# Four of sixteen eigenvalue sweeps moved from the expert layer to the routing stage before it

## What was changed

The bisection beside the experts runs two passes with six sweeps each in place of eight. Each of the four groups of the routing stage gets one sweep, dealt out in pieces by `beside`: one before each of the four scalings, twelve before the bias, two behind each of the five steps of the choice (before the wait for that step), eight behind the choice, and what is left behind `inverse`. The number of sweeps is the same.

```diff
-BESIDE_FFN = ((2, 8),)
+BESIDE_FFN = ((2, 6),)
...
-            def first_of(eq, one, width, peak, source, small):
+            def first_of(eq, one, width, peak, source, small, beside):
...
-                small(v.tensor_reduce(M16[:, peak, :], source, AX.X, ALU.max))
-                small(v.tensor_tensor(eq, source, spread(M16[:, peak, :]), ALU.is_ge))
-                small(v.tensor_tensor(eq, eq, iota, ALU.mult))
-                small(v.tensor_reduce(M16[:, 5, :], eq, AX.X, ALU.min))
-                small(v.tensor_tensor(one, spread(M16[:, 5, :]), iota, ALU.is_equal))
+                def settled(ins):
+                    n = small.made(ins)
+                    beside(2)
+                    small.wait(n)
+
+                settled(v.tensor_reduce(M16[:, peak, :], source, AX.X, ALU.max))
+                settled(v.tensor_tensor(eq, source, spread(M16[:, peak, :]), ALU.is_ge))
+                settled(v.tensor_tensor(eq, eq, iota, ALU.mult))
+                settled(v.tensor_reduce(M16[:, 5, :], eq, AX.X, ALU.min))
+                settled(v.tensor_tensor(one, spread(M16[:, 5, :]), iota, ALU.is_equal))
...
-            def logits(g):
+            def logits(g, beside):
                 for u in range(GROUP):
+                    beside(1)
                     at("f0", "spread", g, u)
                     v.tensor_tensor(NX[:, u, :], CX[:, u, :], PS[:, 4 + u, :], ALU.mult).then_inc(S["f0", "norm"], 1)
+                beside(12)
                 dve.wait_ge(S["f0", "lg"], g + 1)
...
+            def one_sweep():
+                lc = Chain(dve, leaf_v)
+                lc.restart()
+                steps = leaf_sweeps(lc, 1)
+
+                def beside(pieces):
+                    for _ in range(pieces):
+                        next(steps, None)
+
+                def rest():
+                    for _ in steps:
+                        pass
+
+                return beside, rest
...
             with dve.Fori(0, NT // GROUP - 1) as g:
                 dve.sem_clear(S["f0", "small"])
-                logits(g)
+                beside, rest = one_sweep()
+                logits(g, beside)
                 centre("f0", g + 1)
-                choice(g)
+                choice(g, beside)
+                beside(8)
                 inverse(g + 1)
+                rest()
                 dve.wait_ge(S["f0", "kept"], g * GROUP + GROUP)
             dve.sem_clear(S["f0", "small"])
-            logits(NT // GROUP - 1)
-            choice(NT // GROUP - 1)
+            beside, rest = one_sweep()
+            logits(NT // GROUP - 1, beside)
+            choice(NT // GROUP - 1, beside)
+            rest()
             dve.wait_ge(S["f0", "kept"], NT)
```

More of the change, by code:

```diff
@@ L972, in logits, with choice @@
                  .then_inc(S["f0", "lgs"], 1)
-            def choice(g):
+            def choice(g, beside):
                 dve.wait_ge(S["f0", "lgs"], g + 1)
-                first_of(EQ0[:, :, :], ONE0[:, :, :], E0, 0, LG[:, :, :], Chain(dve, S["f0", "small"]))
+                first_of(EQ0[:, :, :], ONE0[:, :, :], E0, 0, LG[:, :, :], Chain(dve, S["f0", "small"]), beside)
                 v.nop().then_inc(S["f0", "oh"], 1)
+            def one_sweep():
[9 more added lines that the diff above has]
+                return beside, rest
             centre("f0", 0)
```

## The program it belongs to

```python
x = x + _L0_gnn_ref(_layernorm(x), adj, ...)      # two graph products, then LSTMs
x = x + _L0_ffn_ref(_layernorm(x), ...)           # 32 experts, top 1
x = x + _L1_gnn_ref(_layernorm(x), adj, ...)      # needs U
x = x + _L1_ffn_ref(_layernorm(x), ...)           # 8 experts, top 2

# _L0_ffn_ref
logits = xf @ router_w.T + router_b
idx = jnp.argmax(logits, axis=-1)
h = relu(einsum('nd,ndh->nh', xf, W1[idx]) + b1[idx])
out = relu(einsum('nh,nhd->nd', h, W2[idx]) + b2[idx])

# _L1_gnn_ref
L = jnp.diag(deg) - A
_, U = jnp.linalg.eigh(d_inv_sqrt[:, None] * L * d_inv_sqrt[None, :])
```

## Where the time went without the edit

| what | before |
|---|---|
| median of 3 runs | 1684.16 us (1683.94 to 1686.73) |
| the profiled execution | 1684.07 us, span 1682.3 us |
| PE busy, share of the span | 1341.3 us, 80% |
| DVE busy, share of the span | 1230.4 us, 73% |
| mean granted PE clock | 0.848 |
| 780 to 800 us (routing): PE, DVE busy; PE clock | 17.82, 7.68 us; 0.83 |
| 900 to 1000 us (experts): PE, DVE busy; PE clock | 100.00, 89.99 us; 1.00 |

### Its profile

One profiled execution on the slowest core, in us unless ns is written; L12 is line 12 of the kernel. 1 busy time (PEld: TensorE's weight loads), 2 busy tenths in 40 slices (PEclk: granted clock), 3 DMA queues, 4 the chain that ended last, 5 costly groups with the idle time before them and its releaser, 6 DMA issues.

```text
span 1682.3 us, 20665 instructions
## 1 busy us (share of the span) xinstructions
PE 1341.3 (80%) x4980; PEld 836.6 (50%) x4980; DVE 1230.4 (73%) x6115; ACT 662.1 (39%) x1252; POOL 378.8 (23%) x401
## 2 busy tenths in 40 slices
PE   3777767478868778989899999997888349999960
PEld 2555656233335443457633333335777238888850
DVE  5777777798989997534699898683666528888864
ACT  0121111265334333532233333332344238888850
POOL 1000000000000000330440000000477735666660
PEclk9665565599988888998899999998898669999985
DMA  9994000000000000000130000000011147777749
GB/s 342 338 334 146 1 1 1 0 0 1 0 0 0 0 0 1 0 0 1 70 131 1 1 1 0 1 0 2 28 56 52 51 142 234 248 244 247 246 139 299
DMA packets 88521, 141.34 MB, mean 84 GB/s; under 512 B 17281, under 2 KB 65569, under 8 KB 87393
## 3 DMA queue, kind: packets, MB, share of 16 engines
q1 hardware_dynamic: 79328, 121.34, 22.8%
q0 software_dynamic: 9088, 18.89, 3.2%
HBM read 72.14 MB, written 67.99 MB: 83 GB/s over the span
## 4 chain that ended last, share of the span: by engine, by line
PE 60%; DVE 24%; POOL 4%; issue 4%; ACT 3%; DMA 2%; SPq 2%; POOLq 0%; ACTq 0%; DVEq 0%
PE PS L1657 8%; PE PS L1647 7%; PE PS L1587 6%; PE PS L1594 6%; PE PS L1748 4%; PE PS L1750 4%; PE PS L1749 4%; POOL slots L496 4%; PE PS L1498 3%; PE PS L1649 2%; PE PS L1685 2%; PE PS L1477 2%; PE PS L1527 2%; PE PS L1695 2%; PE PS L1626 1%
## 5 line engine op out<-in xcount | busy, mean ns | idle before, releaser
L1587 PE MATMUL PS<-Hh,WL 128*128 x504 | 225.4, 599 | 59.3 <-ACT CX L1360 42.0
L1587 PEld LDWEIGHTS PS<-Hh,WL 128*128 128x128 f32 x504 | 105.7, 213 | 172.7 <-issue 160.9
L458 POOL TENSOR_TENSOR X<-X,Hh 128x512 f32<-128x512 f32 x16 | 26.5, 1693 | 718.6 <-DVE Hh L939 718.6
L503 POOL DMA_INDIRECT shares_out<-NXT,SEND x156 | 159.7, 1024 | 116.1 <-DVE NXT L1271 76.9
L1397 ACT ACTIVATE CX<-PS,B 128x512 f32<-128x512 f32 x128 | 87.2, 685 | 189.0 <-PE PS L1649 188.9
L496 POOL DMA_INDIRECT slots<-XROW,SLOT x128 | 123.8, 967 | 90.8 <-DVE SLOT L1188 50.4
L1657 PE MATMUL PS<-CX,W 128*128 128x512 f32 x256 | 141.9, 641 | 0.0
L1594 PE MATMUL PS<-NX,WL 128*128 128x512 f32 (+1 forms) x288 | 123.1, 575 | 22.8 <-DVE NX L939 22.8
L1288 DVE TENSOR_TENSOR HIDL<-NX,HIDH 128x512 fp32r<-128x512 f32 x156 | 109.2, 700 | 41.8 <-ACT NX L1455 37.5
L1647 PE MATMUL PS<-Hh,W 128*128 (+1 forms) x256 | 133.2, 602 | 1.2 <-ACT WL L1378 0.9
L1454 ACT ACTIVATE HIDH<-PS,BT 128x512 fp32r<-128x512 f32 x156 | 107.4, 688 | 35.2 <-PE PS L1750 23.4
(11 more groups left out here) (456 smaller groups left out, 3063.2 us busy)
## 6 DMA issues: line engine op xcount, KB each, us to landing
slots<-LG SPq DMA_DIRECT2D x30, 1188.0 KB, 16.2
W1T<-wsplit SPq DMA_DIRECT2D x39, 512.0 KB
W2T<-wsplit SPq DMA_DIRECT2D x39, 512.0 KB, 4.7
XR<-slots SPq DMA_DIRECT2D x39, 264.0 KB, 2.8
XROW<-shares_out SPq DMA_DIRECT2D x16, 512.0 KB, 6.7
X<-xT SPq DMA_DIRECT2D x4, 1024.0 KB, 7.8
W<-f1w SPq DMA_DIRECT2D x2, 2048.0 KB, 13.2
wsplit<-W1T SPq DMA_DIRECT2D x8, 512.0 KB, 2.7
```

What stands on the lines that cost most here:

```text
L503: g.indirect_dma_start(shares_out, bass.IndirectOffsetOnAxis(ap=SEND[:, k % SENDS, q:q + 1], axis=0), BACK[:, k % 2, q * P:(q + 1) * P], N ...
L1587: ins = mm(wide(PS[:, 4 * u + k, :], p), WIH[:, p - 1, k, :], window(p, i, u, t), start=True, stop=(t == 0))
```

## Measured

Change in run time: +1.2%.

The changed kernel takes 1705.07 us (median of 4 runs, 1704.44 to 1708.59) against 1684.70 us before, measured beside it; the ratio is 1.0125, with a 95% interval from 1.0109 to 1.0141. It is slower by 20.4 us between the medians and by 21 us by the ratio.

The account below looks back on a forecast made before the run. TensorE was taken to pace the experts, and VectorE to be on the routing stage's path. Three groups at 5 us and one at 7 us gave 22 us more: 1706 us, range 1696 to 1715, 91% slower.

Parts of the forecast that it names:

- No gain where the sweeps were taken from: Bisection beside the experts: TensorE sets the pace, so removing four of sixteen sweeps lengthens VectorE's 8.2 us wait, gaining nothing.
- The pieces before the scalings and behind the choice are hidden: Routing stage: these pieces cost nothing, lying in the wait for the spread and beneath TensorE's 5.36 us of flags.
- The pieces between the steps of the choice are paid for: Five dependent choice steps leave no gap, so ten pieces (21 instructions) add some 4 us a group.
- The twelve pieces before the bias: Before the logits' bias: 31 instructions, some 5.6 us, overrunning the waits by about 1 us per looped group, nearly 3 last.
- Three looped groups at 5 us each: Routing stage's first three groups: each loses 5 us to pieces in the choice and overrun before the bias.
- The last group at 7 us: Routing stage's last group: loses 7 us, having no centring wait to take up the pieces before the bias.
- The rival, faster by an earlier factorisation: Pieces fit into the waits and an earlier factorisation shortens VectorE's wait at L1124; 1680 us, 4% chance of faster.
- The wait that was to shrink: VectorE's 4.1 us wait at L1124, which the case for faster expected to shrink with an earlier factorisation.

## Review

### Why the prediction was right in its total and wrong in its terms

The forecast was 1706 us, slower by 22 us; the changed kernel took 1705.07 us against 1684.70 us, slower by 20 to 21 us.

The main cause of the loss: the sweeps were moved from a stretch that TensorE paces, where they cost nothing, into a routing stage whose path runs through VectorE. That stage, from its first spread to the first expert product, grew by 23.7 us (88.4 to 112.1 us). The largest part is VectorE standing still behind GpSimd, which splits weights during the last group. With only that splitting held back until the last choice was made, the stage fell by 12.4 us, to 99.7 us; 11.3 us of that are VectorE's bias and choice in the last group, and 1.1 us TensorE's flags at a higher granted clock (0.70 for 0.57). With the pieces between the steps of the choice taken out as well, the stage fell to 91.8 us, within some 3 us of what it took before the change.

- **No gain where the sweeps were taken from: right.** The forecast booked nothing there. VectorE's wait before the product with the eigenvalues grew from 8.2 to 61.8 us. With four sweeps left out altogether the kernel took 1685.24 us against 1685.12 us.
- **The pieces before the scalings and behind the choice are hidden: right.** In the third looped group the scalings followed one another at 0.89 us (804.36, 805.25, 806.14, 807.03), as before the change, and the sweep ended at 825.1 us, while TensorE's flags ran until 828.55.
- **The pieces between the steps of the choice are paid for: right, but sized at 4 us a group where 2.1 us were measured** (5.73 us for the choice in a looped group, against 3.60 us). The step that was mis-sized is adding up instruction durations. The records of short instructions overlap: the timeline of the changed kernel between two steps of the choice shows it.

```profile
817.63 0.68 DVE L957 TENSOR_TENSOR EQ<-LG,M 128x512 f32<-128x512 f32 x1
818.23 0.14 DVE L699 TENSOR_TENSOR lf<-lf 64x1 f32<-64x1 f32 x1
818.30 0.17 DVE L700 TENSOR_TENSOR SCRATCH<-lf 64x16 f32<-64x16 f32 x1
818.51 0.21 DVE L701 SCALAR_TENSOR_TENSOR lf<-lf 64x1 f32<-64x1 f32 x1
818.64 0.15 DVE L702 COPY SCRATCH<-SCRATCH 64x4 f32<-64x4 f32 x1
818.72 0.34 DVE L708 TENSOR_TENSOR SCRATCH<-SCRATCH 64x60 f32<-64x60 f32 x2
818.98 0.68 DVE L958 TENSOR_TENSOR EQ<-EQ,iota_e 128x512 f32<-128x512 f32 x1
```

  The records of the six small instructions add up to 1.01 us, but they span only 0.75 us up to the next step (818.23 to 818.98), and the first of them begins before the record of the choice step ends. The next step starts 1.35 us after the one before it, where it was 0.73 us without them (788.65 to 789.38): 0.62 us. Start to start is the price, not the sum of durations.
- **The twelve pieces before the bias: sized at 5.6 us, 4.55 us measured** (807.64 to 812.19 in a looped group). The forecast set them against two waits of VectorE, 2.8 us for the logits and 1.9 us in the centring, and let 1 us a group overrun. The wait for the logits is gone after the change, and that in the centring is shorter (4.4 us in all, 7.7 before), so the waits did take pieces up; an overrun of 1 us a group isn't to be told from the stage's own variation of 3 us. In the last group, which has no centring and where the forecast let nearly 3 us overrun, with the splitting out of the way the bias came 1.7 us later after the first spread than before (9.07 against 7.40 us), not 3 us.
- **Three looped groups at 5 us each: wrong, 2 to 3 us each.** From the first spread of the first group to that of the last it took 78.1 us (751.43 to 829.52), 9.1 us more than before (69.0 us; 71.5 us in the kernel with four sweeps left out, so 6.6 to 9.1 us), and 78.1 us again with no sweep in the last group. Of the 9.1 us, 1.9 us are a term that the forecast did not have: the flags of the three groups took 6.36, 5.63 and 6.28 us at granted clocks of 0.57, 0.64 and 0.58, where before they took 5.90, 5.36 and 5.16 us at 0.61, 0.68 and 0.71. Ahead of the third of them TensorE had been busy for 2.67 of 5.77 us (816.50 to 822.27), and before the change for 2.69 of 3.66 us.
- **The last group at 7 us: wrong, 14.6 us** (34.0 against 19.4 us). The step that failed gave the last group the loop's cost plus the missing centring, as if VectorE ran there undisturbed. From 834.80 us on GpSimd splits weights, and a sweep's instruction of 0.15 us that met a subtraction lasted 1.19 us. The trace of the kernel before shows it too: three of the steps of its last choice took 0.84, 0.98 and 0.92 us in place of 0.69 us, GpSimd was busy for 16.97 of the 20 us from 820 to 840 us, and of the sweep instructions that ran there, behind the choice, L652 took 1.23 us, which takes 0.16 us in the loop after the change.

```profile
829.31 0.98 DVE L953 TENSOR_TENSOR EQ<-EQ,iota_e 128x512 f32<-128x512 f32 x1
...
835.06 1.23 DVE L652 TENSOR_TENSOR lf<-lf 64x15 f32<-64x15 f32 x1
```

  It cost 0.7 us then, since only the choice's few long instructions met it on the path.
- **The total was right by luck.** 15 + 7 us were forecast for the two parts of the stage and 9.1 + 14.6 us came: one was put too high, the other too low, by nearly the same. The third block's start then gave back some 3 us at a higher granted clock (44.2 us for 47.0 us in the profiled executions), which the forecast did not have either.
- **The rival, faster by an earlier factorisation: it did not occur.** The wait that was to shrink stayed 4.1 us. The factorisation did not begin earlier: VectorE stood 61.8 us before it, until TensorE had got to the product with the eigenvalues, in front of its last expert group.

What stays open: with the splitting held back in the kernel before, the time was 1689.33 us, 1.0024 of it, while the profiled execution (1683.21 us) lost nothing; no trace shows where the other executions lost 4 us. So the totals of the kernels with the splitting held back carry a cost of the hold itself, and the 12.4 us are read from the stage, not from the totals.

### What to carry to other kernels

Idle time in an engine's busy share is not room on its path. Between dependent steps whose records followed one another at 0.02 to 0.03 us there was little to fill, and 2.1 us a group were paid for work put there, while the same work beneath a stage that another engine paces cost nothing. Before small instructions are moved in time, look at what the neighbour engine does at the new place: here many short vector instructions lost 11.3 us to a busy GpSimd and a few long ones 0.7 us. Price short instructions by their distance from start to start, not by their durations.

### What was not expected of the hardware

- GpSimd's instruction can be the one that is stretched: where a choice step of 128x512 began with it, a subtraction of 1.26 us took 1.80 us (POOL L472 at 847.22, VectorE's L957 also at 847.22), and VectorE's step kept its 0.68 us.
- `tensor_scalar` of 64x16 was held by GpSimd (0.28 us became 1.19 us beside a subtraction), that of 64x1 was not (0.15 us beside a cast, 0.14 us beside a subtraction).
- After TensorE's pause for a DMA, at the start of the third block, the same 32 products took 3.96 us in the changed kernel, 5.44 us before, and 6.72 us with the splitting held back, at granted clocks of 1.00, 0.68 and 0.54 over the stretch (1.00 and 0.50 being the levels of 2.4 and 1.2 GHz). From that pause to the first store of rows it made up to 5.0 us; in the profiled executions it hid 5 of the 12.4 us that the stage gained with the splitting held back, and 5 of the 15.7 us that it gained with no sweep in the last group.
